# A five-layer graph network on one core: the output stages of the two GAT layers moved into their edge sweeps

**Profiler page.** One profiled execution on the slowest core, in us unless ns is written; L12 is line 12 of the kernel. 1 busy time (PEld: TensorE's weight loads), 2 busy tenths in 40 slices (PEclk: granted clock), 3 DMA queues, 4 the chain that ended last, 5 costly groups with the idle time before them and its releaser, 6 DMA issues. The chain is left out here.

```text
span 6421.9 us, 96234 instructions
## 1 busy us (share of the span) xinstructions
PE 4896.8 (76%) x20493; PEld 2972.0 (46%) x20493; DVE 2637.5 (41%) x7938; ACT 1462.2 (23%) x4037; POOL 4033.8 (63%) x4164
## 2 busy tenths in 40 slices
PE   3888888456666666799999968688888758888885
PEld 2666666234444445344444445344444434444443
DVE  3222222310000003577777744454555434555545
ACT  2111111411111113222222256111111131111112
POOL 2777777157777750677777700677777527777772
PEclk9999999755555557899999977566666656666665
DMA  4333333144444431455555500444444334444442
GB/s 120 105 105 105 104 105 105 31 131 107 106 106 106 105 75 33 138 164 164 164 163 165 154 12 14 95 109 108 107 108 108 84 56 105 104 104 105 104 104 55
DMA packets 708654, 664.66 MB, mean 103 GB/s; under 512 B 343499, under 2 KB 539724, under 8 KB 707645
## 3 DMA queue, kind: packets, MB, share of 16 engines
q1 hardware_dynamic: 575357, 387.42, 21.7%
q0 software_dynamic: 133120, 275.45, 18.3%
HBM read 582.59 MB, written 86.59 MB: 104 GB/s over the span
## 5 line engine op out<-in xcount | busy, mean ns | idle before, releaser
L1079 POOL DMA_INDIRECT soft_rows<-table,soft_idx x2496 | 2456.2, 984 | 1491.9 <-issue 734.7
L1188 PEld LDWEIGHTS psum<-soft_message,soft_onehot 128*64 128x64 f32 x4992 | 774.2, 180 | 755.5 <-issue 648.0
L1188 PE MATMUL psum<-soft_message,soft_onehot 128*64 128x136 f32 (+2 forms) x4992 | 974.7, 357 | 191.9 <-DVE soft_message L1326 183.0
L640 POOL DMA_INDIRECT edges1n_rows<-table,edges1n_idx x832 | 784.9, 943 | 430.2 <-issue 253.0
L640 POOL DMA_INDIRECT edges0n_rows<-table,edges0n_idx x832 | 792.5, 953 | 355.2 <-issue 253.3
L1172 PE MATMUL psum<-soft_onehotT,soft_dst_cols 64*16 64x512 f32 (+1 forms) x832 | 613.1, 829 | 57.7 <-DMA soft_dst_cols<-adst 49.2
L1121 ACT ACTIVATE soft_window<-psum 64x136 f32<-64x136 f32 (+2 forms) x624 | 171.6, 275 | 2098.9 <-PE psum L1188 2095.8
L771 PE MATMUL psum<-L_We,edges0n_attrs 64*128 64x128 f32 x1664 | 430.3, 437 | 201.3 <-DVE edges0n_term L882 193.2
L755 PE MATMUL psum<-edges1n_rows,edges1n_onehot 128*64 128x129 f32 x1664 | 407.7, 426 | 214.9 <-DMA edges1n_rows<-table,edges1n_idx 214.9
L855 DVE TENSOR_TENSOR sums<-sums,psum 128x64 f32 x416 | 90.3, 217 | 1027.3 <-PE psum L788 972.5
L771 PEld LDWEIGHTS psum<-L_We,edges0n_attrs 64*128 64x128 f32 x1664 | 369.8, 325 | 283.6 <-DVE edges0n_term L882 187.3
(11 more groups left out here) (240 smaller groups left out, 6511.8 us busy)
## 6 DMA issues: line engine op xcount, KB each, us to landing
soft_onehotT<-onehotsT SPq DMA_DIRECT2D x624, 128.0 KB
soft_onehot<-onehots SPq DMA_DIRECT2D x624, 128.0 KB, 2.1
soft_attrs<-in_ea128T SPq DMA_DIRECT2D x208, 256.0 KB
soft_rows<-table,soft_idx POOLq DMA_INDIRECT x2496
edges0n_attrs<-in_ea64T SPq DMA_DIRECT2D x208, 128.0 KB, 2.6
onehots<-edges0n_onehot SPq DMA_DIRECT2D x208, 128.0 KB
edges1n_onehot<-onehots SPq DMA_DIRECT2D x208, 128.0 KB
onehotsT<-edges1n_flat SPq DMA_DIRECT2D x208, 128.0 KB, 2.5
```

The source lines that it names most:

```text
L640: pool.indirect_dma_start(rows[:, k, t, :], None, table, bass.IndirectOffsetOnAxis(idx[:, k, t:t + 1], 0)).then_inc(s.gathered[k], 16)
L1079: pool.indirect_dma_start(rows[:, k, t, :], None, table, bass.IndirectOffsetOnAxis(idx[:, k // 4, k % 4, t:t + 1], 0)).then_inc(s.gathered ...
L1188: last = pe.matmul(window_bank, onehot[:, k, b], message[:, g.slot(2), b, :], start=b == 0, stop=b == TPG - 1)
```

**Timings so far.**

| what | before |
|---|---|
| time, median of three runs | 6422.95 us |
| profiled execution, its own time | 6423.73 us |
| span of that execution | 6421.9 us |
| TensorE busy | 4896.8 us (76%) |
| VectorE busy | 2637.5 us (41%) |
| ScalarE busy | 1462.2 us (23%) |
| GpSimd busy (gathers) | 4033.8 us (63%) |
| mean granted TensorE clock | 0.75 |

**Computes.**

```python
def gat_conv(x, src, dst, W, att_src, att_dst, bias, heads, out_ch):
    h = (x @ W).reshape(N, heads, out_ch)
    e = leaky_relu((h * att_src).sum(-1)[src] + (h * att_dst).sum(-1)[dst], 0.2)
    e = exp(e - segment_max(e, dst)[dst])
    alpha = e / (segment_sum(e, dst)[dst] + 1e-16)
    return segment_sum(h[src] * alpha[:, :, None], dst).reshape(N, heads * out_ch) + bias

h = layer_norm(x, axis=-1); h = maximum(h, 0)
h = elu(gat_conv(h, src, dst, W1, ..., heads=4, out_ch=32))     # layer 4
x = x + elu(gat_conv(h, src, dst, W2, ..., heads=1, out_ch=128))  # layer 5
```

**Patch.** The output work of layers 4 and 5 becomes a class `GatNodes`, whose stages are run inside the steps of the sweep, in 25 chunks of 256 nodes. The first stage of chunk `c` is run at step `8 * (c + 4)`, the later ones a step or more behind it each, and the store 14 steps behind. The sweep's loop over steps goes on to step 238, beyond the 208 groups, and its first 64 steps are unrolled where 16 were. A test in the set-up phase makes sure that the windows have passed a chunk by then; otherwise the general path is taken, which keeps the old phase. All chunks share one PSUM bank. The transposed one-hots are loaded for two groups at once, in 128 partitions, and in layers 4 and 5 one matmul forms the destination logits of two groups. The gathers read from the first 6,400 rows of the table.

```diff
+CN = 256
+CB = CN // P
+NCH = -(-N // CN)
+BEHIND = 4
+STEPS = 8
+def chunk_of(t, off):
+    n = t.base - off
+    c = At(t.i, n // STEPS - BEHIND, AROUND // STEPS)
+    return c if n % STEPS == 0 and (t.i is not None or 0 <= c.base < NCH) else None
...
+class GatNodes:
...
+        self.wide, self.dens = bank[:, 0:CN], bank[:, CN:CN + CB * self.H]
+        self.proj = bank[:, 0:CB * (D + 2)].rearrange("p (b f) -> p b f", b=CB)
+    def stage(self, act, c, t):
+        k, s = c.slot(2), self.s
+        freed(act, s.node_major, c)
+        settle(act)
+        act.activation(self.sum_in[:, k], self.sb.sums[:, chunk_nodes(c)], ACT.Copy)
+        act.activation(self.den_in[:, k], self.sb.weight_sums[0:self.H, chunk_nodes(c)], ACT.Copy).then_inc(s.staged[k], 1)
+    def to_nodes(self, pe, c, t):
+        k, s = c.slot(2), self.s
+        pe.wait_ge(s.staged[k], c.nth())
+        passed(pe, s.ratio if self.last else s.rows, c)
...
+    def act_steps(self, act, t):
+        node_steps(act, t, (0, self.stage), (3, self.parts))
+        if not self.last:
+            node_steps(act, t, (6, self.copy_elu), (8, self.rows_out))
+    def pe_steps(self, pe, t):
+        node_steps(pe, t, (1, self.to_nodes))
+        if not self.last:
+            node_steps(pe, t, (5, self.flip_elu), (7, self.project))
+    def dve_steps(self, v, t):
+        node_steps(v, t, (2, self.ratio), (4, self.combine))
...
+    FIRST = AROUND if full else 4 * AROUND
+    LAST = G + LAG if full else STEPS * (NCH - 1 + BEHIND) + 14
...
-        onehotT = tile("onehotT", [W, AHEAD, GE])
+        onehotT = tile("onehotT", [2 * W, 4, GE])
...
+        nodes = None if full else GatNodes(nc, io, sb, tile, layer, sb.psum[:, 2, :])
...
-                    sp.dma_start(onehotT[:, k], io.onehotsT[bass.ds(g.times(1), 1)].rearrange("a w n -> (a w) n")).then_inc(s.onehotT[k], 16)
+                    if g.slot(2) == 0:
+                        sp.dma_start(onehotT[:, pair(g)], io.onehotsT[bass.ds(g.times(1), 2)].rearrange("a w n -> (a w) n")).then_inc(s.onehotT[pair(g)], 16)
...
+                    if nodes:
+                        node_steps(sp, t, (14, nodes.store))
-                sweep16(nc, sp, G + LAG - 2, step)
+                sweep16(nc, sp, LAST, step, FIRST)
+                if nodes:
+                    nodes.all_stored(sp)
...
-                        pool.indirect_dma_start(rows[:, k, t, :], None, table,
+                        pool.indirect_dma_start(rows[:, k, t, :], None, table[0:NCH * CN],
...
+                    if nodes:
+                        if chunk_of(t, 0) is not None:
+                            added(act, t)
+                        nodes.act_steps(act, t)
...
-                    pe.matmul(lane_bank[g.half()], dst_cols[:, j], onehotT[:, g.slot(AHEAD)], start=j == 0, stop=False).then_inc(s.edge_term, 1)
+                    pe.matmul(lane_bank[g.half()], dst_cols[:, j // 2], onehotT[:, pair(g)], start=j == 1, stop=False).then_inc(s.edge_term, 2)
...
         edge_phase(nc, io, sb, 3)
-        gat_out_phase(nc, io, sb, False)
         edge_phase(nc, io, sb, 4)
-        gat_out_phase(nc, io, sb, True)
```

More of the change, by code:

```diff
@@ L43 @@
 LAG = BATCH + 3
+CN = 256
[3 more added lines that the diff above has]
+STEPS = 8
+CHECKS = G // STEPS - BEHIND + 1
 AROUND = 16
@@ L128, in sweep, with sweep16 @@
         emit(At(None, s))
-def sweep16(nc, eng, last, emit):
-    rounds = G // AROUND - 1
-    for t in range(AROUND):
+def sweep16(nc, eng, last, emit, first=AROUND):
+    rounds = (G - first) // AROUND
+    for t in range(first):
         emit(At(None, t, AROUND))
@@ L138, in sweep16, with node_steps, chunk_nodes, chunk_blocks @@
         for j in range(AROUND):
-            emit(At(i, AROUND + j, AROUND))
+            emit(At(i, first + j, AROUND))
     for t in range(G, last + 1):
         emit(At(None, t, AROUND))
+def chunk_of(t, off):
+    n = t.base - off
+    c = At(t.i, n // STEPS - BEHIND, AROUND // STEPS)
+    return c if n % STEPS == 0 and (t.i is not None or 0 <= c.base < NCH) else None
+def node_steps(eng, t, *stages):
+    for off, stage in stages:
+        c = chunk_of(t, off)
+        if c is not None:
+            stage(eng, c, t)
+def chunk_nodes(c):
+    return bass.ds(c.times(CN), CN)
+def chunk_blocks(sb, c):
+    return sb.x[:, bass.ds(c.times(CB), CB), :]
+def chunk_rows(table, c):
+    return table[chunk_nodes(c), :].rearrange("(b p) f -> p b f", p=P)
 def chunks(nc, eng, stages):
@@ L206, in setup_phase @@
     s = sems(nc, "setup", "loaded", "prep_loaded", "relative", "starts", "starts_stored", "masked", "folded", "fold_copied",
-             "widest", "widest_T", "narrow", "att", "inside", "cont")
+             "widest", "widest_T", "narrow", "att", "inside", "cont", "behind")
     loads = [
-        (sb.lane_mask, io.lane_mask), (sb.lane_head, io.lane_head),
+        (sb.chunk_ends, io.chunk_ends), (sb.lane_mask, io.lane_mask), (sb.lane_head, io.lane_head),
         (sb.lane_expand8, io.lane_expand8), (sb.lane_expand4, io.lane_expand4), (sb.ones, io.ones_lanes),
@@ L255, in setup_phase @@
         widest_all = tile("widest_all", [1, 1])
+        behind = tile("behind", [1, CHECKS])
+        too_late = tile("too_late", [1, 1])
         psum = sb.psum
@@ L318, in _ @@
                 v.tensor_reduce(widest_all, psum[0:1, 2, 0:P], AX, ALU.max).then_inc(s.narrow, 1)
+                v.tensor_tensor(behind, sb.chunk_ends, sb.window_row[:, STEPS * TPG * (BEHIND - 1)::STEPS * TPG], ALU.is_gt).then_inc(s.behind, 1)
+                v.wait_ge(s.behind, 1)
+                v.tensor_reduce(too_late, behind, AX, ALU.max).then_inc(s.behind, 1)
+                v.wait_ge(s.behind, 2)
                 v.wait_ge(s.narrow, 1)
+                v.scalar_tensor_tensor(widest_all, too_late, float(NARROW), widest_all, ALU.mult, ALU.max).then_inc(s.narrow, 1)
+                v.wait_ge(s.narrow, 2)
                 v.tensor_scalar(sb.narrow, widest_all, float(NARROW), None, ALU.is_lt).then_inc(s.narrow, 1)
@@ L482, in edge_phase @@
         edge_sweep(nc, io, sb, layer, False)
+        if layer == 3:
+            gat_out_phase(nc, io, sb, False)
+        if layer == 4:
+            gat_out_phase(nc, io, sb, True)
 def edge_sweep(nc, io, sb, layer, narrow):
@@ L942, in edge_sweep, with __init__, ratio, parts @@
     phase_end(nc, s)
+class GatNodes:
+    def __init__(self, nc, io, sb, tile, layer, bank):
+        self.io, self.sb, self.last = io, sb, layer == 4
+        self.H = 1 if self.last else 4
+        self.bias = sb.L3_b2 if self.last else sb.L3_b1
+        self.s = sems(nc, f"nodes{layer}", staged=2, node_major=2, den=2, inverse=2, ratio=2, biased=2, low=2, relu=2, exp=2,
+                      elu=2, out=2, eluT_psum=2, eluT=2, proj=2, rows=2, stored=2)
+        self.sum_in = tile("sum_in", [P, 2, CN])
+        self.den_in = tile("den_in", [self.H, 2, CN])
+        self.den = tile("den", [P, 2, CB, self.H])
+        self.val = tile("val", [P, 2, CB, D])
+        self.low = tile("low", [P, 2, CB, D])
+        self.high = tile("high", [P, 2, CB, D])
+        self.elu = tile("elu", [P, 2, CB, D])
+        self.eluT = tile("eluT", [P, 2, CN])
+        self.rows = tile("node_rows", [P, 2, CB, D + 2])
+        self.wide, self.dens = bank[:, 0:CN], bank[:, CN:CN + CB * self.H]
[10 more added lines that the diff above has]
+        passed(pe, s.ratio if self.last else s.rows, c)
+        settle(pe)
+        for b in range(CB):
+            pe.transpose(self.wide[:, piece(b)], self.sum_in[:, k, piece(b)], self.sb.ident)
+        for b in range(CB):
+            last = pe.transpose(self.dens[:, b * self.H:(b + 1) * self.H], self.den_in[:, k, piece(b)], self.sb.ident[0:self.H, 0:self.H])
+        last.then_inc(s.node_major[k], 1)
+    def ratio(self, v, c, t):
+        k, s, H = c.slot(2), self.s, self.H
+        v.wait_ge(s.node_major[k], c.nth())
+        v.tensor_scalar(self.den[:, k], self.dens.rearrange("p (b h) -> p b h", b=CB), 1e-16, None, ALU.add).then_inc(s.den[k], 1)
+        v.wait_ge(s.den[k], c.nth())
+        v.reciprocal(self.den[:, k], self.den[:, k]).then_inc(s.inverse[k], 1)
+        v.wait_ge(s.inverse[k], c.nth())
+        freed(v, s.elu, c)
+        v.tensor_tensor(self.val[:, k].rearrange("p b (h c) -> p b h c", h=H), self.wide.rearrange("p (b h c) -> p b h c", b=CB, h=H),
+                        self.den[:, k].unsqueeze(3).broadcast_to([P, CB, H, D // H]), ALU.mult).then_inc(s.ratio[k], 1)
+        v.wait_ge(s.ratio[k], c.nth())
+        v.tensor_tensor(self.val[:, k], self.val[:, k], self.bias.unsqueeze(1).broadcast_to([P, CB, D]), ALU.add).then_inc(s.biased[k], 1)
+        v.wait_ge(s.biased[k], c.nth())
+        v.tensor_scalar(self.low[:, k], self.val[:, k], 0.0, None, ALU.min).then_inc(s.low[k], 1)
+    def parts(self, act, c, t):
+        k, s = c.slot(2), self.s
+        act.wait_ge(s.biased[k], c.nth())
+        freed(act, s.elu, c)
+        act.activation(self.high[:, k], self.val[:, k], ACT.Relu).then_inc(s.relu[k], 1)
```

(112 more changed lines are left out.)

**After the run.** New time over old: 0.9796, so faster.

The changed kernel takes 6297.54 us (median of eight runs, 6292.39 to 6302.14), against 6428.49 us for the kernel before in runs made beside it (eight runs). The ratio is 0.9796, with a 95% interval of 0.9785 to 0.9806: 131 us less. One further run, outside these eight, took 6309.72 us. The profiled execution took 6296.11 us, its span is 6294.4 us.

The account below looks back on a forecast made before the run. The prediction took GpSimd issuing the row gathers to bound the sweeps of layers 4 and 5. Shorter tails save 82.6 us and 55.7 us, 138 us in all, less 10 us given back: 6423 - 128 = 6295 us, range 6262 to 6345 us.

Parts of the forecast that it names:

- The tails: After the last add of layers 4 and 5: serial 107.6 us and 75.7 us become 25 us and 20 us.
- The sweeps are bound by the gathers, so the other engines keep up: Sweeps of layers 4 and 5: gathers and issue gaps fill layer 5's 780 us stretch, never waiting for consumers.
- The halved one-hot matmuls buy nothing by themselves; they pay TensorE for the chunks: Sweeps: halving matmuls of 221.2 us per 780 us gains nothing alone, but pays TensorE for new transposes and projections.
- I give back 10 us for set-up, unrolled steps and chunk 22: Loss of 10 us: longer set-up, unrolled first 64 steps, and chunk 22's work inside the drain.
- The way to end slower: Sweeps: 50 chunks stall TensorE's and VectorE's queues beyond the gathers' slack, 4 us net each, 6495 us; slower had chance 0.07.

**Why the prediction was right in its time, and where a step failed.**

Main cause: the two output phases of layers 4 and 5 ran alone, 107.6 us between layer 4's last add and the next sweep's first load, and 75.7 us behind layer 5's last add. Moved into the sweeps over the edges they leave tails of 25.4 us and 17.4 us, 140.5 us less. The kernel became 131 us faster (ratio 0.9796, 0.9785 to 0.9806); in the profiled executions 15 us were given back in layer 4's sweep. The pace of a sweep is told below by the time from its first to its last add to the sum of weights: 1064.0 us in layer 4 and 1062.9 us in layer 5 before, 1080.6 us and 1063.3 us after.

**The tails.** The prediction took 25 us and 20 us for them: in each layer the last two chunks of 256 nodes, one after the other, and 8 us for store and end. They measured 25.4 us and 17.4 us. A chunk costs 6.7 us in layer 4 and 3.8 us in layer 5 (predicted 8.5 and 6), store and end of phase 10.1 us and 8.3 us. The sum of the savings, 138 us predicted, was 140.5 us. That it came so near is in part luck. In layer 4 two chunks were taken 3.6 us too long together, store and end 2.1 us too short, and the 1.5 us from the last add to the first transposes were not in the sum. The 8 us for store and end came from no row: behind the issue of the kernel before's last store 15.3 us had passed.

**"The sweeps are bound by the gathers, so the other engines keep up": failed as put.** It rested on a row in which gathers and gaps of 0.3 us filled the whole stretch. With half of the gathers of layers 4 and 5 left out, the kernel before took 6421.78 us, where it had 6427.25 us, and the adds of its sweeps spanned the same 1064 and 1063 us. The chain through TensorE, ScalarE and VectorE could not go faster than the gathers. Taking work off that chain alone brought nothing either: with the one-hots loaded and multiplied two groups at a time and nothing else changed, the kernel took 6447.4 us. Two limits stood level at 5.1 us per group, and the row shows one of them. A part of the gathers' busy time was itself waiting, 28 to 29 us in each of the two sweeps, beside VectorE operations with two SBUF inputs. In the changed kernel the statement is true: with the same gathers left out it fell by 72 us to 6225.23 us. Each of these cuts is one run.

**"The halved one-hot matmuls buy nothing by themselves; they pay TensorE for the chunks": right, though layer 5 did not need the pay.** The pairing, one matmul for the destination logits of two groups, made the kernel slower by itself, 6447.4 us, ratio 1.0028 (1.0017 to 1.0038). The node chunks without the pairing gained only half, 6359.37 us, ratio 0.9902 (0.9879 to 0.9926). The pairing takes the chain through TensorE below the gathers' pace (adds of 1030 and 1038 us with half of the gathers, chunks and all), and without it layer 4's adds take 1135 us with all gathers and 1137 us with half. In layer 5 the chunks found room without it: adds of 1065.5 us, 2.6 us over the kernel before. So in layer 4 the change works as a pair: the chunks take the tail away, the pairing makes the room.

**"I give back 10 us for set-up, unrolled steps and chunk 22": the size was near, the place was wrong, and that is luck.** The set-up, the unrolled steps and chunk 22 cost next to nothing: the first gather of layer 4 came 2.0 us earlier, not later, and the time from the last gather to the last add stayed at 37.2 and 37.3 us in layer 4 and rose from 35.7 to 36.3 us in layer 5. What was given back is 15.3 us in layer 4's sweep. Its gathers took 44.6 us more than 0.94 us each, against 29.2 us before, and the added time lies beside VectorE operations with two SBUF inputs. This wait was no term of the prediction. The pairing alone brings such a loss as well, with layer 4's adds at 1084.8 us, so it needs no chunks. With VectorE's forward scan, the running maximum over the edges, reading one operand from PSUM, layer 4's adds fell to 1062.4 us.

**The way to end slower.** Chunks that stall the in-order queues were priced at 4 us each for 50 chunks. Chunks did slow a sweep where the pairing was left out, but in layer 4 only: 71.2 us over 25 chunks, 2.8 us each. A part of that goes with the clock, which no term of the prediction had: TensorE was busy 0.88 of the time at a granted clock of 0.58, against 0.82 at 0.67 before, and the same matmul on the one-hots took 924 ns where it had taken 816 ns.

What stays open: why the pairing shifts the scans against the gathers so that more are hit in layer 4 and not in layer 5; how much of the pairing's loss of 20 us lies in layer 4, as one profile tells it; and how much of the 71 us is work and how much the granted clock.

**What to carry to other kernels.**

A serial phase between two long sweeps is worth its length, less the pieces that must follow the last step (here 43 of 183 us stayed), if the others fit under the sweep's limit, but look for the second limit first: an engine whose row is full is not proof that the others have slack. One run with half of that engine's work left out told it here. When added work goes onto an engine that stands level with the limit, take as much off it in the same change, and expect each part alone to show less than its share or the wrong sign: here the one lost 20 us and the other gained 68 of the 131.

**What the runs showed of the hardware.**

An indirect gather issued by GpSimd took 0.94 us, and up to 1.92 us when it started while VectorE ran an operation with two SBUF inputs, even one on 16 or on 4 partitions only. It then ended about 0.76 us after that operation. A scan with one input in PSUM did not hold it (99 gathers started inside one, the longest took 0.95 us), nor did a scan that started 0.11 us behind the gather. The Trainium skill's page "SBUF — State Buffer", section "Who interferes with whom", says that a VectorE instruction with at most one SBUF input, outside the two-port modes, does not contend with GpSimd, and that the order of issue decides who blocks. The trace agrees with the first by those 99 gathers. With the second it agrees on the gather's side, held by a scan that ran already and not by a later one; that a scan is held by a gather is not seen, as the scan took its 1.21 us in either order. The wait of a held gather counts as its busy time in the profile, 28 to 29 us in each of layers 4 and 5 in the kernel before.
